# 64-row score tiles in double steps, three fill banks, x alone on SyncE's queue, down weights in eight pieces

## The edit

- Scores: a step covers two key tiles and both heads. Q is stored once, [128, T], not twice with zeros; the score product of one head takes 64 rows of K and Q (256 columns), and each of the two score banks holds one head's two key tiles. 128 steps become 64 double steps; products with V come one double step later.
- Q's bias is added by one VectorE instruction on 128 rows, where VectorE and ScalarE did 64 rows each. The filler "e" is one product where it was two.
- Fills rotate over three banks (5, 6, 7). The scores of query 0 ("s") and the ranking ("r") become fillers.
- SyncE's queue carries x without the small constants, which are one tensor now, on ScalarE's queue, with V's bias. The first half of Wv is loaded in two pieces; the loads of the second half of Wv, of the next Wqk and of the mask move in GpSimd's order. The first tile is applied before the second tile's statistics are awaited.
- `load_draw` (a routed down weight half) is issued in eight pieces: those of the first half between raw loads 4 to 11, those of the second between the stores and fetches of rows.

```diff
 def filler(it):
     for i, grp in enumerate(groups):
         out.append((grp, 8))
         if i < 4:
-            out.append((("e", it, i), 2))
+            out.append((("e", it, i), 1))
+        elif i == 4:
+            out.append((("s", it), 1))
+        elif i == 9 and it == 1:
+            out.append((("r",), 1))
...
-BANKPOS = {key: i for i, key in enumerate(BANKSEQ)}
+BANK = {key: 5 + (i % 2 if i < len(FIRST) else (i - len(FIRST)) % 3) for i, key in enumerate(BANKSEQ)}
+BEFORE = {key: next((k for k in reversed(BANKSEQ[:i]) if BANK[k] == BANK[key]), None) for i, key in enumerate(BANKSEQ)}
...
-            pe.matmul(pb[g % 2][:, 0:2 * n], Kp[it % 2][:, 128 * kt:128 * (kt + 1)],
-                      Qp[it % 2][:, :, 128 * kt:128 * kt + n], start=True, stop=True).then_inc(
-                sc_mm.sem, sc_mm.tick(g))
+            for kt in (2 * s, 2 * s + 1):
+                n = 256 if kt < 15 else 128
+                for hh in range(2):
+                    rows = slice(64 * hh, 64 * hh + 64)
+                    mm = pe.matmul(pb[hh][:, 256 * (kt % 2):256 * (kt % 2) + n], Kp[it % 2][rows, 128 * kt:128 * (kt + 1)],
+                                   Qp[it % 2][rows, 128 * kt:128 * kt + n], start=True, stop=True)
+            mm.then_inc(sc_mm.sem, sc_mm.tick(G))
...
+        for G in range(NDS):
+            scores(G)
+            for key, i, last in STEPS[G][0]:
                 fill(key, i, last)
+            if G >= 1:
+                pv(G - 1)
+            for key, i, last in STEPS[G][1]:
                 fill(key, i, last)
...
         rstd(0)
+        apply(0)
+        s.dma_start(out=bvb, in_=dbv.broadcast_to([128, D])).then_inc(bv_in.sem, 16)
         rstd(1)
-        apply(0)
+        apply(1)
         rstd(2)
-        apply(1)
...
+        for G in range(NDS):
+            exp(2 * G)
+            exp(2 * G + 1)
+            for key, i, last in STEPS[G][0]:
                 if last:
                     fill_evac(key)
+            if G >= 1:
+                den_rec(G - 1)
+            for key, i, last in STEPS[G][1]:
                 if last:
                     fill_evac(key)
...
-            if nt == 6:
+            if nt == 9:
+                load_wqk(1)
+            if nt == 11:
+                g.dma_start(out=mask.rearrange("p a b -> p (a b)"), in_=dmask).then_inc(mask_in.sem, 16)
+            if nt == 13:
                 g.dma_start(out=wv[1].rearrange("p t d -> p (t d)"), in_=dWv[1]).then_inc(wv_in[1].sem, 16)
-            if nt == 10:
-                load_wqk(1)
-                g.dma_start(out=mask.rearrange("p a b -> p (a b)"), in_=dmask).then_inc(mask_in.sem, 16)
...
-        load_draw(0)
         load_raw(2)
+        load_raw(3)
         g.wait_ge(slot_vec.sem, slot_vec.at("row2", 1))
         g.wait_ge(z_out[0].sem, 256)
         g.wait_ge(z_out[1].sem, 256)
         for j in range(3):
             fetch_z(j)
-        for f in range(3, 16):
+        for f in range(4, 16):
             load_raw(f)
-        load_draw(1)
+            if f < 12:
+                load_draw(0, f - 4)
         for j in range(4 * NG):
+            if j < 16 and j % 2 == 0:
+                load_draw(1, j // 2)
             store_y(j)
             if j + 3 < 4 * NG:
                 fetch_z(j + 3)
...
         sy.dma_start(out=stx[0], in_=dx[0:128, :]).then_inc(x_in[0].sem, 16)
-        sy.dma_start(out=wrs.rearrange("p t e -> p (t e)"), in_=dWr).then_inc(small_in.sem, 16)
-        sy.dma_start(out=rbs[:], in_=drb.broadcast_to([128, NE])).then_inc(small_in.sem, 16)
-        sy.dma_start(out=bqk[:], in_=dbqk).then_inc(small_in.sem, 16)
```

More of the change, by code:

```diff
@@ L20 @@
 VR = 192 * NP
-LAG = 3
-NPT = 5
+NPT = 4
 NST = 16 * NP
+NDS = 8 * NP
 NG = 9
@@ L61, in _masks @@
     up0 = np.maximum(up, (p == 0).astype(np.float32))
-    first = np.concatenate([low, up0, low, up0], axis=1)
+    first = np.concatenate([low, up0, low, up], axis=1)
     rest = np.concatenate([low, up, low, up], axis=1)
@@ L161, in emit @@
     vones = part(hTr, 16384, [NT * VR // 2], F32).rearrange("p (k a b) -> p k a b", k=NT, a=3 * NP)
-    Qp = [part(e0, 0, [2, T]), part(e1, 0, [2, T])]
+    Qp = [part(e0, 0, [T]), part(e1, 0, [T])]
     Kp = [part(e2, 4096 * i, [T]) for i in range(2)]
@@ L220, in emit @@
     pbT = [pb[3].bitcast(BF16), pb[7].bitcast(BF16)]
-    ident_in, mask_in, small_in = signal("ident_in"), signal("mask_in"), signal("small_in")
+    ident_in, mask_in = signal("ident_in"), signal("mask_in")
     x_in = [signal(f"x_in{i}") for i in range(4)]
-    wv_in = [signal(f"wv_in{i}") for i in range(2)]
+    wv_in = [signal(f"wv_in{i}") for i in range(3)]
     wqk_in = [signal(f"wqk_in{i}") for i in range(2)]
@@ L261, in fill_bank @@
     def fill_bank(key):
-        return pb[5 + BANKPOS[key] % 2]
+        return pb[BANK[key]]
     def chunk_bank(c):
@@ L307, in first_v @@
             for td in range(8):
+                if nt == 0 and td == 4:
+                    pe.wait_ge(wv_in[2].sem, 16)
                 mm = pe.matmul(pb[nt % 3][:], xnT[:, td, 128 * nt:128 * (nt + 1)], wv[0][:, td, :],
@@ L318, in fill @@
             if i == 0:
[L319 to L322, removed]
+                before = BEFORE[key]
+                if before is not None:
+                    if before[0] in "es":
                         pe.wait_ge(fill_act.sem, fill_act.at(*before))
-                    if before[0] != "e":
+                    else:
                         pe.wait_ge(fill_vec.sem, fill_vec.at(*before))
@@ L346, in fill @@
                                start=(i == 0), stop=(i == 7))
-            else:
+            elif key[0] == "e":
                 it, c = key[1:]
                 lo = 256 if c == 0 else 0
[L350 to L355, removed]
+                pe.wait_ge(k0_vec.sem, k0_vec.at("k", it))
+                pe.wait_ge(fill_vec.sem, fill_vec.at("q", it, c))
+                mm = pe.matmul(bank[:, lo:512], K0z[it % 2][:], Qp[it % 2][:, 512 * c + lo:512 * (c + 1)],
+                               start=True, stop=True)
+            elif key[0] == "s":
+                it = key[1]
+                pe.wait_ge(fill_vec.sem, fill_vec.at("k", it, 3))
+                pe.wait_ge(k0_vec.sem, k0_vec.at("q", it))
+                for kt in range(16):
+                    mm = pe.matmul(bank[:, 2 * kt:2 * kt + 2], Kp[it % 2][:, 128 * kt:128 * (kt + 1)],
+                                   Q0z[it % 2][:], start=True, stop=True)
+            else:
+                pe.wait_ge(slot_vec.sem, slot_vec.at("h0b"))
+                pe.wait_ge(set_vec.sem, set_vec.at("ones"))
+                pe.wait_ge(tri_in.sem, 16)
+                pe.matmul(bank[:, 0:16], tri, h0b, start=True, stop=False, skip_group_check=True)
+                for nt in range(NT):
+                    mm = pe.matmul(bank[:, 1 + nt:17], onesb, h0b[:, nt:nt + 1].broadcast_to([128, 16 - nt]),
+                                   start=False, stop=(nt == NT - 1), skip_group_check=True)
@@ L356, in fill, with scores @@
             if last:
                 mm.then_inc(fill_mm.sem, fill_mm.tick(*key))
[L359 to L362, removed]
-            else:
[L364 to L367, removed]
+        def scores(G):
+            it, s = divmod(G, 8)
+            if G == 0:
+                pe.wait_ge(v_vec.sem, v_vec.at(NT - 1))
+            else:
+                pe.wait_ge(exp_act.sem, exp_act.at(2 * G - 1))
+            if s % 2 == 0:
+                pe.wait_ge(fill_vec.sem, fill_vec.at("k", it, s // 2))
+                if s == 0:
@@ L378, in pv @@
[L378 to L389, removed]
+            elif s < 7:
+                pe.wait_ge(fill_vec.sem, fill_vec.at("q", it, s // 2 + 1))
@@ new lines, in scores, with pv, stationary @@
+            for kt in (2 * s, 2 * s + 1):
[5 more added lines that the diff above has]
+            mm.then_inc(sc_mm.sem, sc_mm.tick(G))
+        def pv(G):
+            it, s = divmod(G, 8)
+            P = [pt[(2 * G + hh) % NPT] for hh in range(2)]
+            def stationary(kt, hh):
+                return V[:, kt, 192 * it + 64 * hh:192 * it + 64 * hh + 128]
+            if G == 0:
@@ L390, in pv @@
                 pe.wait_ge(rt_vec.sem, rt_vec.at("dhl"))
                 pe.wait_ge(set_pool.sem, set_pool.at("V"))
-            if kt == 0 and it == 4:
+            if G == 8 * 4:
                 pe.wait_ge(fill_vec.sem, fill_vec.at("v", NT - 1))
[L394 to L400, removed]
@@ L401, in pv @@
-            for hh in range(2):
[L402 to L405, removed]
+            if s == 0 and G >= 3:
+                pe.wait_ge(nrm_vec.sem, nrm_vec.at(G - 3))
+            pe.wait_ge(msk_vec.sem, msk_vec.at(2 * G))
+            pe.wait_ge(msk_pool.sem, msk_pool.at(2 * G + 1))
+            for hh in range(2):
+                pe.matmul(chunk_bank(G)[:, 256 * hh:256 * hh + 256], stationary(2 * s, hh), P[hh][:, 0:256],
+                          start=(s == 0 and hh == 0), stop=False, skip_group_check=True)
@@ L406, in pv @@
```

(180 more changed lines are left out.)

112 lines of the change are left out of this document (27 added, 85 removed).

## The computation

```python
xn = layernorm(x)
# attention: key j is seen by query i if 0 <= i - j <= 128, or i == 0, or j == 0
mask = ((cols <= rows) & (rows - cols <= 128)) | (rows < 1) | (cols < 1)
attn = softmax(where(mask, Q @ K.T * 64 ** -0.5, -1e9))
a = (attn @ V) @ Wo.T + bo
# feed-forward: the chosen expert's result times its weight (1.0 up to rounding), plus the shared expert
w = ste(one_hot(argmax(xn @ W_router + router_bias)))
routed = sum_e(w[e] * ((silu(xn @ Wg[e]) * (xn @ Wu[e])) @ Wd[e]))
shared = (silu(xn @ Sg) * (xn @ Su)) @ Sd
x = x + a + routed + shared
```

## The kernel as it stood

| what | value |
|---|---|
| time, median of 3 | 1150.33 us (1149.29 to 1159.59) |
| profiled execution, its own time | 1151.81 us |
| its span on the slowest core | 1150.0 us |
| spans of the 8 cores | 1129.2 to 1150.0 us |
| TensorE busy | 1057.4 us (92%) |
| VectorE, ScalarE, GpSimd busy | 426.4, 387.8, 265.0 us |
| DMA moved | 99.24 MB, 86 GB/s on average |

### Its profile

How to read it: one execution, slowest core, us unless ns; L and a number is a source line. 1 busy time by engine, 2 the same in 40 slices (tenths; PEclk the granted TensorE clock), 3 DMA queues, 4 the chain that set the end, 5 groups by cost and what they waited for, 6 DMA issues and landing times.

```text
span 1150.0 us, 19577 instructions; the slowest of 8 cores (1129.2 to 1150.0 us)
## 1 busy us (share of the span) xinstructions
PE 1057.4 (92%) x6913; PEld 619.2 (54%) x6913; DVE 426.4 (37%) x808; ACT 387.8 (34%) x718; POOL 265.0 (23%) x296
## 2 busy tenths in 40 slices
PE   1969899988889999999999999989999999968995
PEld 0534445444445444444444444578888888723442
DVE  3554555556553211211111111245455555413331
ACT  2755656677873111111111110012222222313351
POOL 1113223453330000010044432110000000225662
PEclk9989999999998999999999999999999999989998
DMA  8861100223203962220043455493344322383432
GB/s 192 202 187 22 19 8 13 20 20 57 38 1 82 157 116 50 37 37 1 28 136 124 145 147 138 110 176 75 72 74 75 74 55 58 51 183 116 151 123 85
DMA packets 32621, 99.24 MB, mean 86 GB/s; under 512 B 8331, under 2 KB 8331, under 8 KB 29200
## 3 DMA queue, kind: packets, MB, share of 16 engines
q0 software_dynamic: 15344, 67.47, 30.0%
q1 hardware_dynamic: 17184, 30.51, 8.5%
HBM read 124.99 MB, written 22.05 MB: 128 GB/s over the span
## 4 chain that ended last, share of the span: by engine, by line
PE 80%; DMA 8%; DVE 3%; ACT 3%; issue 2%; another core or an unknown queue 1%; DVEq 0%; SPq 0%; POOL 0%; ACTq 0%; POOLq 0%
PE pb L566 10%; PE pb L576 10%; PE pb L496 10%; PE pb L533 10%; PE pb L508 8%; PE pb L603 8%; PE pb L333 8%; PE pb L530 5%; PE pb L339 2%; DMA misc<-z,row 2%; DMA e<-x 2%; DMA e<-GUr 2%; PE pb L374 2%; DMA hT<-x 2%; PE pb L308 1%
## 5 line engine op out<-in xcount | busy, mean ns | idle before, releaser
L333 PE MATMUL pb<-xr,e 128*128 128x512 bf16 x512 | 140.2, 379 | 23.3 <-DVE e L667 10.4
L566 PE MATMUL pb<-xr,e 128*128 128x256 bf16 x1008 | 133.6, 273 | 5.0 <-DMA e<-GUr 4.0
L576 PE MATMUL pb<-xr,e 128*128 128x256 bf16 x1008 | 133.6, 273 | 0.0
L1023 ACT ACTIVATE hT<-pb 128x256 bf16<-128x256 f32 x126 | 48.4, 384 | 232.5 <-PE pb L566 232.5
L496 PE MATMUL pb<-xr,gur 128*128 128x512 bf16 x512 | 121.5, 383 | 0.1
L533 PE MATMUL pb<-e,hT 128*128 128x512 bf16 x512 | 115.7, 379 | 0.0
L566 PEld LDWEIGHTS pb<-xr,e 128*128 128x128 bf16 x1008 | 98.5, 98 | 17.1 <-issue 5.5
L508 PE MATMUL pb<-xr,gur 128*128 128x512 bf16 x448 | 106.7, 381 | 0.0
L603 PE MATMUL pb<-xr,hT 128*128 128x512 bf16 x392 | 93.4, 390 | 12.6 <-DVE misc L887 8.8
L576 PEld LDWEIGHTS pb<-xr,e 128*128 128x128 bf16 x1008 | 98.7, 98 | 11.4
L1077 POOL TENSOR_TENSOR misc<-misc 128x512 bf16<-128x512 bf16 x56 | 64.3, 1149 | 143.1 <-ACT misc L984 143.1
(11 more groups left out here) (152 smaller groups left out, 1346.6 us busy)
## 6 DMA issues: line engine op xcount, KB each, us to landing
e<-GUr POOLq DMA_DIRECT2D x16, 1024.0 KB, 9.1
gur<-GUs POOLq DMA_DIRECT2D x16, 512.0 KB, 6.4
misc<-x SPq DMA_DIRECT2D x32, 256.0 KB, 3.3
z<-misc SPq DMA_DIRECT2D x32, 256.0 KB, 2.1
hT<-x SPq DMA_DIRECT2D x12, 512.0 KB, 6.4
e<-Wqk POOLq DMA_DIRECT2D x8, 512.0 KB, 7.7
e<-Ds POOLq DMA_DIRECT2D x2, 2048.0 KB, 18.5
e<-Dr POOLq DMA_DIRECT2D x2, 2048.0 KB, 17.4
```

The lines of the kernel that those rows point to most:

```text
L333: mm = pe.matmul(bank[:], wqk[it % 2][:, 0 if kind == "q" else 1, i, :], xnT[:, i, 512 * n:512 * (n + 1)], start=(i == 0), stop=(i == 7))
L566: mm = pe.matmul(pb[GB[n % 4]][:, 0:GSLOTS], wts[:, 0, td, :], xs(td, GSLOTS * g, GSLOTS * (g + 1)), start=(td == 0), stop=(td == 7))
L576: mm = pe.matmul(pb[UB[n % 4]][:, 0:GSLOTS], wts[:, 1, td, :], xs(td, GSLOTS * g, GSLOTS * (g + 1)), start=(td == 0), stop=(td == 7))
```

## Measured

Change in run time: -5.5%.

| what | before | after |
|---|---|---|
| time, median | 1149.76 us (10 runs) | 1087.32 us (10 runs) |
| ratio, 95% interval | | 0.9453 [0.9422, 0.9485] |
| profiled execution, its own time | 1151.81 us | 1086.05 us |
| spans of the 8 cores | 1129.2 to 1150.0 us | 1078.5 to 1084.5 us |
| TensorE busy | 1057.4 us (92%) | 1033.0 us (95%) |

The ratio counts undisturbed runs alone: in some executions of any kernel here the cores of one die run at a lower clock for much of the time. The change saves 62 us (5.5%).

What follows compares the result with a forecast made beforehand. TensorE was taken to bound the kernel. Attention 38 us (24 without overlap), start 8, routed part 5.0 and 7 sum to 58 us saved; with 2 us for new waits, 1094 us, range 1074 to 1118 us.

Steps and rivals of the forecast that it cites:

- third bank: Attention stage: a third bank for the fills should take some 18 of the 26.6 us of TensorE idle time.
- attention stage: 95 to 347 us: shorter scores, fewer key-0 fills and a further fill bank together save 38 us, 24 without overlap.
- score products on 64 rows: Attention: two products on different rows run at once, saving 14 us, somewhat likelier; one after the other, nothing.
- key 0: Attention: the key-0 fills lose 32 of 64 products, about 6.5 us with or without overlap of score products.
- slower case: Attention: double steps put exponentials, mask, V product and normalizer in series, 4.4 us each, 282 us; total 1160 us; slower 0.03.
- Routed part: Raw weights ahead of down weights save 5.0 us; down weights in pieces save 7 us of 8.8 idle.
- the last piece comes late: Routed down weights: the last piece lands shortly before its use, so pieces save 7 us, most but not all.
- Start: 22.3 to 95 us: second half of V weights behind x tiles, first tile not awaiting second's statistics; 8 us saved.
- New waits: Whole kernel: 2 us allowed for waits that the change adds.

## Looking back

### Why the prediction was right, and which of its terms were not

**The main cause.** The kernel went from 1149.8 to 1087.3 us chiefly because the attention fills got a third PSUM bank, and TensorE no longer waits for VectorE and ScalarE to empty one. Put into the kernel before alone, with the scores of query 0 and the ranking as fillers, the third bank gave 31 us of the 62 (1118.1 us). Taken out of the changed kernel, it took all 62 back (1148.8 us). The second cause is the place of the down-weight loads in GpSimd's order: with the same pieces issued where the loads stood before, the kernel took 1107.5 us, 20 more. Smaller parts are the single key-0 product (6.3 us of the attention stage) and the start, which is 6.8 us shorter on the middle core, 2.9 of them by the order of its loads.

**The total was right with wrong terms inside.** 1094 us was forecast, 1087.3 came. For the attention stage 38 us were forecast and 37.0 came (254.7 to 217.7 us, median of the cores). They were put together as 14 for score products on 64 rows, 6.5 for key 0 and 18 for the third bank. The runs show about 0.6, 6.3 and 30.1.

**64-row score products: overlap was right, the gain was not.** The forecast priced a double step's four score products by their columns alone: with two at once, half of 128 x 0.218 us goes, 14 us. The overlap is real: with all four products on the same half of the rows the stage grew by 12.0 us, and the next product came 0.54 us after the first of the four, not 0.32. But going from 128-row to 64-row products and back costs about 0.1 us each time, 64 times each. A double step's scores cost a gap of 0.10 us ahead of them and 0.32 us until the next product starts, 0.42 together, where two 128-row products took 0.43. The missing term is the price of the change of shape; the trace shows it also as weight loads that start with their product at that edge and not ahead of it. The Trainium skill (TensorEngine Tiling (Array Packing), Key Properties) says that changing the tiling mode drains TensorE. The trace is in keeping with that, with 0.1 us on each side, but no run shows that draining is the cause: a weight load takes about 0.1 us too. The speedup of up to two that the Trainium skill gives for at most 64 rows (TensorEngine Tiling (Array Packing), Theoretical Speedup) holds inside the group (0.54 to 0.32 us with 0.1 us of edge in both) and is spent at the edges. In all, double steps, 64-row scores and Q's single emptying instruction together are worth, once the third bank is there, what lies between the third bank alone less the second key-0 product (224.6 - 6.3 = 218.3 us) and the change (217.7 us): 0.6 us.

**The third bank was undersized.** The forecast took 18 of the 26.6 us that TensorE was idle in the attention stage. With the third bank alone in the kernel before, the stage fell by 30.1 us and the idle time on the line of the fills went from 23.3 to 0.0 us, with one wait of 1.9 us left. The stage fell by more than the 26.6 us because the profile counts TensorE busy for 0.38 us from a product's start, while the next can start after 0.216: each of the 31 waits was some 0.16 us longer than it shows, about 5 us in all by this estimate. The third bank was also treated as one term among others. In the kernel with double steps it is a condition: with two banks that kernel's attention stage took 274.9 us, 20 more than before the change, with 47 us of waits for VectorE and a granted clock of 0.95. The forecast's slower case, 282 us for the stage, came near that, but it named the chain of exponentials, mask, product with V and normalizer, with 4.4 us a step that no row gave. No run shows that chain as the limit: with two banks TensorE waited for the emptying of fill banks, and with three the stage grew by the 6.3 us that 32 more key-0 products cost.

**Routed part: 12 us forecast, 20 measured.** The forecast was 5 us in the up products and 7 in the down products; with the same pieces back in the loads' old places the kernel lost 20. The mechanism was right: raw weights and row fetches stood behind whole down-weight loads. The size failed in two ways. Only the idle time was counted, 5.0 and 7 us; but products after a wait ran slowly: before the change 14 down products after the 8.8 us wait took 5.22 us, in steady running 3.19, and the granted clock of that stage on the slowest core was 0.95, which is 1.00 now. And the slowest core lost more than the others (141.0 us in routed down, median 132.4); since the slowest core is the metric, its loss is the gain. The fear that the last piece comes late did not show in the profiled execution of the change: routed down takes 123.7 to 124.0 us on all cores, 36 tiles of 3.45 us. But it was not groundless: in the kernel with each key-0 product issued twice, whose routed part is the same, TensorE on one core waited 1.3 us for a down piece and a further 4.0 us for ScalarE's copies of the down weights, and took 130.9 us:

```profile
PE pb L588 <- ACT xr L1009: 4.0, 2, 2.4
PE pb L588 <- DMA gur<-Dr: 1.3, 1, 1.3
```

Such a core can decide the time, which goes by the slowest.

**Start: 8 us forecast, 6.8 on the middle core, 11.8 on the slowest cores compared.** The forecast gave it to loads that no longer stand ahead of the x tiles and to the first tile, which no longer waits for the second's statistics. The first transposes now start at 10.5 instead of 22.3 us on the slowest cores; on the middle core some 5 of these 12 us are lost again, and transfers of x still stand in the chain. With the second half of Wv, the next Wqk and the mask loaded in their old order the middle core's start was 2.9 us longer, so the loads are under half of the gain.

**New waits: 2 us forecast.** The waits for other engines that are left in the attention stage add up to 2 to 5 us on the eight cores, the largest 1.7 us, not all of them new; this was about right.

### What to carry to other kernels

When TensorE's fillers wait for emptied PSUM banks, look first for a bank that a rare small job holds, and give the job a filler's slot: one more bank in the rotation can be worth the whole idle time, and a coarser step may need it. Price products on part of the rows with the edges: short groups between full-row products can give back all that the overlap saves. Where one queue carries both bulk loads and small fetches that something waits for, order them by when they are needed, and judge the gain on the slowest core.

### What the runs showed of the hardware that was not expected

- Each change between 128-row and 64-row products cost about 0.1 us on TensorE, with the weight load not ahead of its product at that edge; inside the group, two products of 256 columns on different rows took the time of one. The trace shows the edge; whether draining or the weight load itself, which takes about 0.1 us too, is its cause was not tested separately.
- Pauses cost twice: with the fills of the changed kernel back on two banks, TensorE waited 47 us in a 281 us attention stage on the slowest core and had a granted clock of 0.95 there, its fill products averaging 397 ns against 380 with three banks.
